# Attention and linear layer on eight cores: head 30's output operands kept on chip, operand loads and first low-rank matmuls moved

**Trace summary.** How to read it: one execution, slowest core, us unless ns; L and a number is a source line. 1 busy time by engine, 2 the same in 40 slices (tenths; PEclk the granted TensorE clock), 3 DMA queues, 4 the chain that set the end, 5 groups by cost and what they waited for, 6 DMA issues and landing times.

```text
span 3147.9 us, 37676 instructions; the slowest of 8 cores (3113.3 to 3147.9 us)
## 1 busy us (share of the span) xinstructions
PE 3063.8 (97%) x13994; PEld 1397.2 (44%) x14277; DVE 2606.3 (83%) x2265; ACT 2157.9 (69%) x2167; POOL 220.0 (7%) x245
## 2 busy tenths in 40 slices
PE   4999999999999999999999999999999999799999
PEld 3444444444444444444444444444444444244444
DVE  7645555999999999999999999999999999855555
ACT  6000005999999999999999999999999999500000
POOL 0000010001100100110010011001001000011110
PEclk9889999999999999999999999999999999899999
DMA  9678887213411521341152134115213312778875
GB/s 271 135 154 166 168 172 128 48 32 58 76 24 37 89 53 37 58 76 25 34 91 50 41 57 76 24 31 93 48 41 60 64 24 47 214 177 179 177 170 131
DMA packets 234110, 286.13 MB, mean 91 GB/s; under 512 B 148544, under 2 KB 164416, under 8 KB 227016
## 3 DMA queue, kind: packets, MB, share of 16 engines
q0 software_dynamic: 34704, 137.90, 26.6%
q1 hardware_dynamic: 198504, 144.49, 16.6%
q10 hardware_dynamic: 720, 1.31, 0.1%
HBM read 357.57 MB, written 47.71 MB: 129 GB/s over the span
## 4 chain that ended last, share of the span: by engine, by line
PE 94%; DMA 3%; DVE 1%; ACT 1%; issue 1%; SPq 0%; DVEq 0%
PE p_q L330 14%; PE p_sc L427 14%; PE p_sc L424 14%; PE p_ctx L441 14%; PE p_ctx L439 14%; PE p_sc L378 6%; PE p_sc L497 6%; PE p_ctx L497 3%; PE p_q L378 3%; PE p_ctx L378 3%; PE p_q L497 3%; DMA xo<-ctxspill 1%; DMA xr<-x 1%; DMA sinv<-sinT 1%; PE p_q L355 1%
## 5 line engine op out<-in xcount | busy, mean ns | idle before, releaser
L612 ACT ACTIVATE ex<-p_sc 128x1024 bf16<-128x1024 f32 x2048 | 2070.8, 1023 | 121.0 <-PE p_sc L427 32.1
L828 DVE TENSOR_TENSOR acc<-acc,pair 128x2048 f32<-128x2048 f32 x480 | 1096.4, 2284 | 3.3
L427 PE MATMUL p_sc<-qt,KT 128*128 128x512 bf16 x2017 | 764.9, 379 | 2.1
L424 PE MATMUL p_sc<-qt,KT 128*128 128x512 bf16 x2009 | 762.0, 379 | 2.0
L441 PE MATMUL p_ctx<-ex,V 128*128 128x512 bf16 x2008 | 761.5, 379 | 2.4
L439 PE MATMUL p_ctx<-ex,V 128*128 128x512 bf16 x2003 | 759.6, 379 | 3.0 <-ACT ex L612 0.3
L330 PE MATMUL p_q<-xnT,wq_t 128*128 128x512 bf16 x2060 | 743.8, 379 | 3.6 <-DVE t L763 1.8
L956 DVE TENSOR_TENSOR pair<-ex 128x2048 bf16<-128x2048 bf16 x480 | 583.6, 1216 | 103.1 <-ACT ex L612 102.0
L330 PEld LDWEIGHTS p_q<-xnT,wq_t 128*128 128x128 bf16 x2112 | 206.6, 98 | 250.6 <-issue 1.9
L424 PEld LDWEIGHTS p_sc<-qt,KT 128*128 128x128 bf16 x2048 | 200.2, 98 | 253.3 <-ACT ex L612 16.9
L439 PEld LDWEIGHTS p_ctx<-ex,V 128*128 128x128 bf16 x2048 | 200.3, 98 | 242.6 <-ACT ex L612 1.2
(11 more groups left out here) (151 smaller groups left out, 1952.0 us busy)
## 6 DMA issues: line engine op xcount, KB each, us to landing
wq_t<-wq POOLq DMA_DIRECT2D x33, 1024.0 KB, 10.3
fslot<-wf POOLq DMA_DIRECT2D x64, 512.0 KB, 7.7
oslot<-wo POOLq DMA_DIRECT2D x64, 512.0 KB, 14.0
xr<-x SPq DMA_DIRECT2D x16, 1024.0 KB, 13.2
cb<-xt SPq DMA_DIRECT2D x64, 256.0 KB, 6.6
part<-cb SPq DMA_DIRECT2D x64, 256.0 KB, 6.3
out<-ob SPq DMA_DIRECT2D x64, 256.0 KB, 5.8
recip<-inv SPq DMA_DIRECT2D x31, 512.0 KB, 3.7
```

What stands on the lines that cost most here:

```text
L424: m0 = t.matmul(p_sc[i % 2][:, 0:512], kt, q[:, 0:512], start=True, stop=True)
L427: t.matmul(p_sc[i % 2][:, 512:1024], kt, q[:, 512:1024], start=True, stop=True).then_inc(s_sc, 1)
L612: s.activation(ex[:, e:e + R], p_sc[i % 2][:, :], AF.Exp, scale=ISQ)._wait_ge(s_sc, i + 1).then_inc(s_ex, 1)
L828: v.tensor_add(acc[:, :], acc[:, :], pair[g % 3][:, :])._wait_ge(s_pr, 8 + 16 * j + g + 1).then_inc(s_ac, 1)
```

**Old kernel.**

- time, median of 3: 3148.3 us (3125.52 to 3613.05)
- profiled execution: time / span: 3149.49 us / 3147.9 us (slowest core, core 6)
- cores' spans: 3113.3 to 3147.9 us
- granted TensorE clock, cores 0 to 5 / 6 and 7: 0.993 to 0.997 / 0.987
- TensorE busy: 3063.8 us (97%)
- VectorE busy: 2606.3 us (83%)
- ScalarE busy: 2157.9 us (69%)
- chain that ended last: PE 94%, DMA 3%, DVE 1%, ACT 1%

**Reference program.**

```python
xn = layernorm(x)
q = rope((xn @ Wq).reshape(B, S, 32, 128).transpose(0, 2, 1, 3))
K, V = kv_cache[block_table]                 # 8192 keys, 8 kv heads, each for 4 of the 32 heads
attn = softmax(q @ K.T / sqrt(128)) @ V      # per head
a = attn.reshape(B, S, 4096) @ Wo
f = xn @ W.T + b + lora                      # lora: rank 8, 16, 32 or 64 per row, by a gate
return x + a + f
```

**Change tried.** Chunk 15 of xo[0] and the even half of head 30 for xo[3] are written by VectorE straight into the operands, and neither is spilled; the loads of xo[0] and xo[3] take 15 chunks, not 16. With no spill of head 30, SyncE comes to the operand loads as soon as s_pq allows. Two operand loads now stand between the parts of the row-sum transfers of head 30. The low-rank matmuls of products 0 and 3 both follow product 3, and the two spread_sums stand in front of products 2 and 4, not of 1 and 2.

```diff
-    def row_sum_dmas(e, j):
+    def partial_sums(e, j):
         e.wait_ge(s_ra, j + 1)
         for a in range(4):
             e.dma_start(out=rsq[:, 32 * a:32 * a + 32],
                         in_=rs4[32 * a:32 * a + 32, :]).then_inc(s_da, 16)
+
+    def inverses(e, j):
         e.wait_ge(s_inv, 3 * j + 3)
...
-                if j == 31 and tt == 60:
+                if j == 31 and tt == 62:
                     threshold_spread()
...
         for i in O_FIRST:
-            if i in (1, 2):
-                spread_sums(i - 1)
+            if i in (2, 4):
+                spread_sums(i // 2 - 1)
             o_weights(0, i)
             t.wait_ge(s_xo[i], 64 if i in (4, 5) else 16)
             if i == 0:
                 t.wait_ge(s_ex, 2048)
+                t.wait_ge(s_xc, 1)
+            elif i == 3:
+                t.wait_ge(s_qs, 76)
             elif i == 4:
                 t.wait_ge(s_ev, 64)
-            if i in (0, 3):
-                o_chunks(0, i, range(16))
-                low_rank(0, i).then_inc(s_op, 1)
-            else:
-                o_chunks(0, i, range(15))
+            o_chunks(0, i, range(16 if i in (0, 3) else 15))
+            if i == 3:
+                low_rank(0, 0).then_inc(s_op, 1)
+                low_rank(0, 3).then_inc(s_op, 1)
...
-            if j % 2:
+            if j % 2 and j < 31:
                 s.wait_ge(s_se2, 16 * ((j + 1) // 2))
...
             v.wait_ge(s_nm, j + 1)
+            if j == 30:
+                v.wait_ge(s_pq, 66)
+                v.tensor_add(xo[3][:, 7680:8192], even[:, 0:512], even[:, 512:1024]
+                             ).then_inc(s_qs, 1)
+                v.tensor_copy(xo[0][:, 7680:8192], even[:, 0:512]).then_inc(s_xc, 1)
+                return
...
             if j > 0:
-                row_sum_dmas(sy, j - 1)
+                partial_sums(sy, j - 1)
+            if j == 31:
+                sy.wait_ge(s_so, 32 * 15)
+                sy.wait_ge(s_sc, TILE[31, 15] + 1)
+                operand(4, 0, 4)
+                sy.wait_ge(s_cx, 64 * 31 + 16)
+                operand(5, 0, 4)
+            if j > 0:
+                inverses(sy, j - 1)
...
-            if j == 31:
-                sy.wait_ge(s_so, 32 * 15)
-                for c in range(2):
-                    sy.wait_ge(s_sc, TILE[31, 16 * c + 15] + 1)
-                    operand(4, 4 * c, 4 * c + 4)
-                    if c == 0:
-                        sy.wait_ge(s_cx, 64 * 31 + 16)
-                        operand(5, 0, 4)
-            if j > 0:
+            if 0 < j < 31:
                 spill(j - 1)
...
+        sy.wait_ge(s_sc, TILE[31, 31] + 1)
+        operand(4, 4, 8)
         sy.wait_ge(s_cx, 64 * 31 + 32)
         operand(5, 4, 8)
         sy.wait_ge(s_pq, 66)
-        sy.wait_ge(s_se, 16 * 16)
-        operand(0, 0, 16)
-        sy.wait_ge(s_se2, 16 * 16)
-        operand(3, 0, 16)
+        sy.wait_ge(s_se, 16 * 15)
+        operand(0, 0, 15)
+        sy.wait_ge(s_se2, 16 * 15)
+        operand(3, 0, 15)
         operand(1, 0, 15)
```

More of the change, by code:

```diff
@@ L166, in build @@
     s_b2 = [sem(f"s_b2{i}") for i in range(2)]
-    s_se2, s_bc, s_k2 = sem("s_se2"), sem("s_bc"), sem("s_k2")
+    s_se2, s_bc, s_k2, s_xc = sem("s_se2"), sem("s_bc"), sem("s_k2"), sem("s_xc")
     idf = sb("idf_s", [128, 128], F32)
```

**After the run.** Run time stayed within half a per cent, down by 0.39%.

| | before | after |
|---|---|---|
| time, median of 20 | 3126.58 us | 3115.26 us |
| lowest | 3124.09 us | 3112.55 us |
| ratio to before, 95% interval | | 0.9961 (0.9947 to 0.9974) |
| profiled execution: time / span | 3149.49 / 3147.9 us | 3121.64 / 3120.1 us |
| cores' spans | 3113.3 to 3147.9 us | 3099.6 to 3120.1 us |

The kernel became 11.3 us faster (0.4%). The forecast was 3130 us in a range of 3106 to 3148, so the time lies inside, but so does the time before, 3126.58 us. The sum was 16 to 17 us, and it was taken off a first reading of 3148.3 us, the median of three, which 17 further runs brought down to 3126.58.

A forecast was written before the change was run, and what follows sets the result against it. TensorE, 97% busy, was taken to set the end. Gains of 16.4 + 1.7 + 1.3 + 1 less 4 us returning gave 16 to 17 us; from 3148.3 us the forecast was 3130 us, range 3106 to 3148.

The forecast's parts named there:

- The sum: All terms, TensorE's end: 16.4 + 1.7 + 1.3 + 1 - 4 = 16 to 17 us gained.
- The start of the burst: SyncE's operand loads, without the spill in front, begin near 2693 us, 12 us earlier; the wait for xo[2] vanishes.
- The rate of the burst: Operand loads during the last attention tiles move at 320 GB/s, about 3.9 MB in advance.
- The size of that term: TensorE's wait for operand xo[2], between last attention tile and output products: all 16.4 us gained.
- The waits that return: In front of product 6, whose operand is still issued near 2730 us: 3 to 5 us of wait return.
- The mask wait: TensorE's wait for the rank mask: 1.7 us gained, as the first low-rank matmuls come one product later.
- the wait for the row sums: TensorE's wait for the folded row sums, before the output products: about 1.3 of 1.9 us gained.
- The clock: After the long wait TensorE ran 15 matmuls in 5.1 us, usually 3.3; perhaps 1 us of that gained.
- The rival to the gain: Second denominator product behind xo[2]'s, two loads ahead of head 30's inverses: last operands later if burst no faster, 3152 us.
- The starting time: Time of the kernel before the change, from which the forecast was taken: 3148.3 us.

**Why the prediction was right on the cause and too large in the sum.**

**The main cause.** The time fell from 3126.58 to 3115.26 us because SyncE came to the large operand loads about 13 us earlier. Before, it stood at the spill of head 30 until VectorE had made the sum that is stored, and the load of xo[0] was issued 13.9 us behind the last gate matmul; without the spill it was issued at 0.5 us. With the loads held back to their old start, and everything else of the change in place, the kernel took 3123.4 us at its lowest, as before the change (3122.8), TensorE waited 19.0 us for operands, and it reached the second block of output products (block 1) 80.0 us behind the last gate matmul (78.6 before the change; medians over the cores). With the loads early and TensorE's new order undone it took 3110.8 us and reached block 1 in 66.1 us. The intervals of these two ratios overlap (0.9930 to 1.0030 and 0.9900 to 0.9975); the lowest times and the waits on all eight cores tell the two apart. So the early start brings all of the 11 us. That head 30 isn't stored and loaded brings nothing by itself; its worth is that the queue's order came free. Whether the loads could have been put in front of the spill with head 30 still spilled was not tried.

**The start of the burst** (12 us earlier, which would end the 16.4 us wait for xo[2]): right. TensorE's wait for xo[2] went from 16.4 to 1.0 us on core 6.

**The rate of the burst** (320 GB/s, as seen during the same attention tiles before): too high. On core 6 the first 20 us of the burst went at 279 GB/s, where before it had started at 325. So xo[2] landed 40.9 us behind the last gate matmul, and not 34 us as the prediction has it (before: 60.2 us).

**The size of that term** (16.4 us): wrong, the first step that failed. It stood in front of product 2, among the first output products, and it was read on core 6, which had the longest operand wait of the eight. The waits for operand loads before were 11.7 to 16.4 us, 13.4 at the median. The trace of every core was there to be read.

**The waits that return** (3 to 5 us, in front of product 6 alone): right for product 6, short in all. In front of product 6 TensorE waited 1.9 to 6.1 us, 3.2 at the median. With the waits in front of products 2, 4 and 5, which the prediction put at nothing, 2.6 to 8.1 us remained, 6.0 at the median. The term of this wait is thus 13.4 - 6.0 = 7.4 us and not 16.4 - 4 = 12.4.

**The mask wait (1.7 us) and most of the wait for the row sums (1.3 of 1.9) as gain:** wrong in kind, the second step that failed. Both waits end before a load that ends later. With TensorE's new order alone the kernel took 3123.5 us against 3122.8, and the operand waits rose from 13.4 to 19.2 us. With the early loads and the old order the kernel reached block 1 in 66.1 us, against 67.5 with the whole change. The row-sum wait itself fell by 0.4 us only, since it ends with VectorE's last sum: TensorE arrives earlier, VectorE doesn't. VectorE began that sum 37.4 us behind the last gate matmul before the change and 37.6 us after it, which is 9.9 and 10.8 us behind the first output product, as this product itself now starts 0.8 us earlier. Two waits of 0.7 and 0.3 us in the last attention tiles, which the sum left out, went too; they stand in front of the same loads. Row by row, 7.4 us of operand waits, 1.7 of the mask, 0.4 of the row sums, 1.0 of the last tiles and 0.7 of the clock (below) make 11.2 us, against 11.1 measured to block 1; but with the loads late none of it was left at the end, and with the loads early the old order was as fast.

**The clock (about 1 us gained):** near the mark over the cores, and wrong in sign on the core it was read from. Between the last gate matmul and block 1, TensorE was not idle for 60.0 us before the change and for 59.3 us after it (medians over the cores, idle times above 0.1 us taken off), 0.7 us less. On core 6 it was 58.8 us before and 60.9 after. Before the change, one run of 15 matmuls took 5.1 us there instead of 3.4 (the prediction has 3.3 as usual), behind a 16.4 us wait. After it there were two runs of 5.08 us, one behind waits of 1.5 and 1.0 us close together and one behind a wait of 3.1 us: 3.4 us lost instead of 1.7. Matmuls started every 0.22 us, and in part of these runs at half of that pace (the lower of the two clock levels, 1.2 GHz against 2.4); over the stretch from 2694 to 2736 us the granted clock was 0.92, against 1.00 in the 34 us before and the 64 us behind it. The Trainium skill, TensorE: Matmul & The Clock Gate, "What's actually happening", says that the gate passes half or all of the clock's pulses by how busy the array has been lately; the trace agrees.

**The rival to the gain** (two operand loads ahead of head 30's inverses, the second denominator matmuls behind product 2): neither took the gain away. SyncE issued the store of the inverses 12.8 us ahead of the last gate matmul on core 6 both before and after the change, so the two loads didn't delay it. The old order came to block 1 1.4 us sooner than the whole change (66.1 against 67.5 us). TensorE's idle time in this stretch was about the same in both (8.0 and 7.8 us at the median); the difference is in the time it was not idle (58.1 and 59.3 us), that is, in how many matmuls ran at half clock.

**The starting time.** 3148.3 us was the median of three runs, and the forecast came off it. Two of the three lay above the third (3125.52), and the cores' spans (six of eight at 3113 to 3122 us) pointed at the lower one. This raised the forecast time by 22 us, and the sum that was too large by 5 to 6 took a part of it back. That the time lies in the range is luck in part: the range of 42 us was nearly four times as wide as the gain, and it held the time before the change as well.

**What holds the rest.** The last operand, xo[6], can only be loaded when VectorE's last row sum has freed its space, 38.9 us behind the last gate matmul. On core 6 its load then took 19.0 us for 1.97 MB, or 104 GB/s. In these 19 us the core moved 4.7 MB: 2.4 MB in SyncE's queue, which are this load and the rest of the operand loads before it, 1.3 MB of weights in GpSimd's and 1.0 MB of partial sums in ScalarE's. From the same issue time the load landed 10.4 us later before the change (68.5 against 58.1 us, medians), when more stood in front of it. So it is the bytes in front of it and beside it that set the landing, and not VectorE's sum alone; whether an earlier issue would bring anything was not tried. The Trainium skill, DMA: Bandwidth & Descriptors, "Queues, rings and completion order", says that each DMA engine takes turns between the queues that have work for it; the trace, with three queues at work in these slices, fits that. When product 6 was given another operand, so that TensorE didn't wait for this load, four cores reached block 1 in 58.7 us and not 67.5, but three of these lost all of it again to weights and partial sums that landed late; over the eight cores 1.8 us were left at the end.

**What to carry to other kernels.**

Where several short waits are followed by one that ends on a transfer, only that transfer's start and rate count: ask when its bytes could begin to move, and what stands in front of it in its queue's order, before moving work on the engine that waits. A store can be worth removing for its place in the order and not for its bytes. A chain names what released a load, and not what it had to pass in the queues: set the issue and the landing of the same load before and after side by side. Read a wait on every core before it becomes a term of a sum, and close gaps one by one only where no later load absorbs them.

**What was not expected of the hardware.**

- Half clock behind very short gaps: on core 6 after the change, 15 matmuls took 5.08 us behind waits of 1.5 and 1.0 us with two float32 matmuls (1.1 us) between them; on core 0 of the same execution, behind the wait of 1.5 us alone, they took 3.40 us.
- The operand burst went at 247 to 326 GB/s on one core while all eight cores computed attention, and at 221 to 299 GB/s once weight and partial-sum loads joined it: adding queues added no rate.
- Of each two neighbouring cores (0 and 1, 2 and 3, 4 and 5, 6 and 7) one had its operands earlier. After the change the last part of xo[5] landed 41.6 to 48.9 us behind the last gate matmul on cores 0, 2, 5 and 7, and at 51.3 to 53.8 us on the other four. The cause was not looked into.
